# The causal table of a retention layer, multiplied inside PSUM on the two diagonal blocks

## The chip, the cores and the metric

One core of a Trainium2 chip runs the whole program. The metric is device time in microseconds, from one execution of the program; lower is better. One core holds TensorE (matmuls), VectorE, ScalarE, GpSimd and the queues that issue transfers; each works through its own list of instructions and waits on semaphores for the others.

## The reference, cut to what matters

A decoder layer of three stages over 32 sequences of 256 tokens and 512 features: self-attention, retention over a second input, and a layer of eight experts with one chosen for each sequence; each is added to its input and normalised. The change lies in the second stage:

```
q, k, v = heads of (query @ W_Q, ctx @ W_K, ctx @ W_V)        # 16 heads of 32
q, k = xpos(q, downscale=False), xpos(k, downscale=True)      # rotated by position
sim = einsum('bhnd,bhsd->bhns', q, k) * decay_mask            # gamma ** (n - s) for s <= n, else 0
ret = einsum('bhns,bhsd->bhnd', sim, v)
ret = (ret - mean) / sqrt(var + eps)                          # per head
out = (ret * silu(query @ g_w.T + g_b)) @ out_w.T + out_b
```

## The kernel before, in words

The three stages run one after the other (self_attention, retention, experts), each over the 32 sequences. In retention the decay is taken out of the scores: gamma to the power of the distance is split into a factor for the query's position and one for the key's, so that the scores of a head need only a table of zeros and ones for causality.

**A pass and its slots.** One pass of `step` handles one sequence and has 16 slots, one for each head. In the same slots it projects, rotates and turns the next sequence and normalises and unites the one before. Every engine has its own `step` with the same slots, and the order of its instructions within a slot is written out by hand; semaphores tie the engines together. The first call has no sequence before it, the last two have no next sequence to project.

**Scores of a head.** TensorE (`scores`, lines 1225 and 1226) writes the transposed scores of head s into one of two PSUM banks (`SB[s % 2]`), 128 partitions by 384 columns: keys 0 to 127 against all 256 queries, then keys 128 to 255 against queries 128 to 255. So columns 0 to 127 and 256 to 383 are the two diagonal blocks; the block between them lies wholly below the diagonal and its part of the table is all ones.

**From scores to operands.** Products of full precision are made of three matmuls over high and low parts, so a head's scores go through three instructions:

- VectorE, `causal_scores` (line 1076): scores times the table `mtab` into the SBUF buffer `sim`, all 384 columns. It waits for the scores and, as there is one `sim`, for its own low part of the head before.
- ScalarE, `sim_hi` (line 964): the high part `sT_hi`, a copy of `sim` rounded to the matmul's format.
- VectorE, `sim_lo` (line 1084): the low part `sT_lo`, `sim` minus `sT_hi`.

`values` (line 1230 on) then multiplies by the values; it waits for the low part (line 1232).

**Order within slot s.** VectorE: low part of head s-1, the causal product of head s, then what the slot has of other work: the low part of a value projection (line 1080), a rotation (lines 1053 to 1059, its last step an addition of two SBUF buffers), turned queries and keys (line 1063), normalising (line 1096), residual and statistics. ScalarE: the high part of head s, then copies out of PSUM (line 970), the high parts of values (949) or turned queries and keys (945); in slot 10 it takes the two high parts of the normed output (line 980) first. TensorE: value products of head s-2, a wait for the causal product of head s-2 (which frees the bank that head s writes), the scores of head s, and then a projection, transposes or the union with the output weights:

```
                        values(e, b[1], h, s % 2)
                    if here:
                        if s % C == 0:
                            pe.wait_ge(s_stack[s // C], STACK * (i + 1))
                        if prev or s >= 2:
                            pe.wait_ge(s_dec, g - 1)
                        scores(s)
```

GpSimd decays the keys, gates the result, makes the heads' reciprocal roots (line 881), spreads them over 1024 columns (line 883), adds the output bias to the residual (line 894), takes low parts of the normed output (889) and splits the second input. Transfers are issued by SyncE: the rows of queries and keys are stacked through six copies for each quarter of the heads.

Of the kernel before, what the change touches and what calls it, by code (L numbers as in the profile page):

```python
# [18 lines left out]
F32 = mybir.dt.float32  # L19
# [3 lines left out]
ACT = mybir.ActivationFunctionType  # L23
ALU = mybir.AluOpType
AX = mybir.AxisListType

P = 128
# [30 lines left out]
def before(hj, par):  # L58

    return (hj, 0) if par else (hj - 1, 1)  # L60
# [608 lines left out]
def retention(nc, sems, NB, x1, ctxT, wT, g_b, out_b, tables, ident, x2):  # L669
# [3 lines left out]
    with ExitStack() as ctx:  # L673
        def sb(name, shape, dt=F32):
            return ctx.enter_context(nc.sbuf_tensor("r_" + name, shape, dt))

        def bank(name):
            return ctx.enter_context(nc.psum_tensor("r_" + name, [P, 512], F32))

        def sem(name):  # L680
            return sems.enter_context(nc.semaphore("r_" + name))
# [3 lines left out]
        idf = sb("idf", [P, P])  # L685
        qtab = sb("qtab", [P, TT, 3, S // 2])
        ktab = sb("ktab", [P, TT, 3, S // 2])
        mtab = sb("mtab", [P, 3 * P])
        dtab = sb("dtab", [P, 3, TT, HEADS])
        sel = sb("sel", [P, C, HEADS])  # L690
        gcol = sb("gcol", [P, C])
# [19 lines left out]
        gate = sb("gate", [P, 2, C, T])  # L711

        q_rot = gate[:].rearrange("p b c t -> p b (c t)").rearrange("p b (k d) -> p b k d", k=TT)
        sim = sb("sim", [P, 3 * P])
        sT_hi = sb("sT_hi", [P, 2, 3 * P], F32R)
        sT_lo = sb("sT_lo", [P, 2, 3 * P], F32R)
        oT_hi = sb("oT_hi", [P, C, T], F32R)
# [14 lines left out]
        SB = [bank(f"scores{k}") for k in range(2)]  # L732
# [8 lines left out]
        s = {n: sem(n) for n in names.split()}  # L741
# [197 lines left out]
        def _(act):  # L939
# [21 lines left out]

            def sim_hi(g, k):
                act.wait_ge(s_dec, g + 1)
                act.activation(sT_hi[:, k], sim[:], ACT.Copy).then_inc(s_shi, 1)  # L964

            def out(hj, par, p):

# [64 lines left out]
        def _(dve):  # L1032
# [36 lines left out]
                dve.tensor_tensor(xT_lo[:, :, ts], VB[t][:].rearrange("p (c t) -> p c t", c=C),  # L1069
                                  xT_hi[:, :, ts].bitcast(F32), ALU.subtract).then_inc(s_xlo, 1)  # L1070

            def causal_scores(g, k, guard):
                dve.wait_ge(s_sc, g + 1)
                if guard:
                    dve.wait_ge(s_slo, g)
                dve.tensor_tensor(sim[:], SB[k][:, 0:3 * P], mtab[:], ALU.mult).then_inc(s_dec, 1)  # L1076

            def value_lo(hj, par, t):
                dve.wait_ge(s_vhi, 2 * (2 * hj + par) + t + 1)
# [1 line left out]

            def sim_lo(g, k):
                dve.wait_ge(s_shi, g + 1)
                dve.tensor_tensor(sT_lo[:, k], sim[:], sT_hi[:, k].bitcast(F32), ALU.subtract).then_inc(s_slo, 1)  # L1084

            def var_decay(hj, par):
                dve.wait_ge(s_var, 2 * hj + par + 1)
# [29 lines left out]
            def step(hj, par, prev, here, proj):  # L1117
                i = 2 * hj + par
                for s in range(HEADS):
                    if (prev or s >= 1) and (here or s < 1):  # L1120
                        sim_lo(16 * i + s - 1, (s - 1) % 2)
                    if prev and s == 4:
                        var_decay(*before(hj, par))
                    if here:
                        causal_scores(16 * i + s, s % 2, prev or s >= 1)
                    if proj:
                        n = after(hj, par)
                        if s - 1 in V_SLOTS:
                            value_lo(*n, V_SLOTS.index(s - 1))
                        if s - 1 in K_SLOTS:  # L1130
                            rotate(*n, K_SLOTS.index(s - 1), True)
                        if s - 1 == X_SLOT:
                            x_lo(*n, 0)
                            x_lo(*n, 1)
                        if s - 1 in Q_SLOTS:
                            rotate(*n, 2 + Q_SLOTS.index(s - 1), prev)
                        if s - 1 in TURN_SLOTS:
                            turned_lo(*n, TURN_SLOTS.index(s - 1))
                    if prev:
                        b = before(hj, par)  # L1140
                        if s == 9:
                            normalise(*b, 0)
                            normalise(*b, 1)
                        if s - 1 in U_SLOTS:
                            residual(*b, U_SLOTS.index(s - 1))
                        if s - 2 in U_SLOTS:
                            finish(*b, U_SLOTS.index(s - 2))
# [38 lines left out]
        def _(pe):  # L1186
# [78 lines left out]
            def step(hj, par, prev, here, proj):  # L1265
                i = 2 * hj + par
                nxt = after(hj, par)
                n = i + 1
                for s in range(HEADS if here else 14):
                    g = 16 * i + s  # L1270
                    if (prev or s >= 2) and (here or s < 2):
                        e, b, h = earlier(hj, par, s, 2)
                        if h == 0:
                            pe.wait_ge(s_vlo, 2 * (2 * b[0] + b[1]) + 2)
                        if h % 2 == 0 and (prev or h >= 4):
                            pe.wait_ge(s_ret, 8 * (2 * b[0] + b[1]) + h // 2 - 1)
                        values(e, b[1], h, s % 2)
                    if here:
                        if s % C == 0:
                            pe.wait_ge(s_stack[s // C], STACK * (i + 1))  # L1280
                        if prev or s >= 2:
                            pe.wait_ge(s_dec, g - 1)
                        scores(s)

                    if proj:
                        if s in K_SLOTS:
                            t = K_SLOTS.index(s)
                            if t == 0:
                                pe.wait_ge(s_ctlo, C * (n + 1))
                            pe.wait_ge(s_gate, 2 * i + t + 1)  # L1290
                            project(t, ct_hi, ct_lo, WK, s_k)
                        if s == X_SLOT:
                            for t in range(TT):
                                pe.wait_ge(s_qklo, 4 * i + 3 + t)
                                turn_x(*nxt, t)
                        if s in Q_SLOTS:
                            t = Q_SLOTS.index(s)
                            pe.wait_ge(s_xlo, 2 * n + t + 1)
                            pe.wait_ge(s_rot, 4 * n + 1 + t)
                            project(t, xT_hi, xT_lo, WQ, s_q)  # L1300
                        if s in V_SLOTS:
                            t = V_SLOTS.index(s)
                            pe.wait_ge(s_rot, 4 * n + 3 + t)
                            project(t, ct_hi, ct_lo, WV, s_v)
                        if s in TURN_SLOTS:
                            c = TURN_SLOTS.index(s)
                            if c >= 2:
                                pe.wait_ge(s_qklo, 4 * n + c - 1)
                            elif prev:
                                pe.wait_ge(s_norm, 2 * i - 1 + c)  # L1310
                            turn_qk(*nxt, c)
                    if prev:
                        b = before(hj, par)
                        if s == 3:
                            if proj:
                                pe.wait_ge(s_xlo, 2 * n + 2)
                            elif here:
                                pe.wait_ge(s_qklo, 4 * i + 4)
                            else:
                                pe.wait_ge(s_norm, 2 * i - 2)  # L1320
                            variances(*b)
                        if s == 8:
                            turn_rstd(*b)
                        if s in U_SLOTS:
                            t = U_SLOTS.index(s)
                            if proj:
                                pe.wait_ge(s_vlo, 2 * n + 2)
                            elif here:
                                pe.wait_ge(s_gate, 2 * i + t + 1)
                            else:  # L1330
                                pe.wait_ge(s_res, 2 * i - 3 + t)
                            unite(*b, t)
                    if proj and s in GATE_SLOTS:
                        k = GATE_SLOTS.index(s)
                        if prev:
                            pe.wait_ge(s_res, 2 * i - 1 + k)
                        else:
                            pe.wait_ge(s_vlo, 2 * n + 2)
                        project_gate(k)
# [456 lines left out]
def shape_tables(np):  # L1796

    f = np.float32
    t = {"ident": np.eye(P, dtype=f), "iota": np.arange(EXPERTS, dtype=f)[None]}
    above = np.arange(P)[None] > np.arange(P)[:, None]  # L1800
    t["causal"] = np.tile(np.where(above, f(NEG), f(0)), (1, 2))
    t["mask"] = np.concatenate([above | np.eye(P, dtype=bool), np.ones((P, P), bool), above | np.eye(P, dtype=bool)], 1).astype(f)
    pos = np.arange(T)[:, None]
    base = (np.arange(0, S, 2) + 0.4 * S) / (1.4 * S)
    scale = base[None] ** ((pos - T // 2) / 512.0)
# [65 lines left out]
```

## Time and profile before

| what | value |
|---|---|
| three runs, us | 4508.33, 4512.54 (median), 4520.43 |
| profiled execution: its span, us | 4507.4 |
| TensorE, busy share of the span | 92% |
| VectorE | 70% |
| ScalarE | 57% |
| GpSimd | 50% |
| mean granted TensorE clock | 0.981 of full speed |

The span runs from the first to the last instruction of one profiled execution, and no separate time of that execution is shown; it is 5.1 us below the median of the three runs. Retention fills the span from about 1700 to 3370 us; its 512 heads are 512 instructions of each of the lines 1076, 964 and 1084. In a timeline, "start us, us" are an instruction's start and duration, and a bracket gives the engine's idle time just before it and what released it. Matmuls overlap, and their ends are modelled, so a wait of TensorE can hide in a longer first matmul.

### The profile page before, as it was taken

To read this page: it belongs to the slowest core of one execution; us is meant where nothing else is said; L and a number is where in the kernel's file an instruction comes from. 1 tells how busy PE (TensorE), PEld (TensorE's weight loads), DVE (VectorE), ACT (ScalarE), POOL (GpSimd) and SP (SyncE) were. 2 spreads that over 40 slices of the span, in tenths; PEclk is the share of its full clock that TensorE was granted. 3 is DMA by queue.
4 is the path that set the end of the run, shared out by engine and by line. 5 is a ranking of instruction groups with operands and counts; after the bars stand their busy time and mean duration, and the time that the engine had idled before them with its cause. 6 is when DMAs were issued, how large, how long until landed. Compare 5 with 4: busy or idle time off the path is not lost. (4 is left out here: it accounts for less than half of the span.)

```text
span 4507.4 us, 86784 instructions
## 1 busy us (share of the span) xinstructions
PE 4159.7 (92%) x27584; PEld 3681.6 (82%) x27584; DVE 3176.2 (70%) x6946; ACT 2588.4 (57%) x7152; POOL 2253.5 (50%) x2334
## 2 busy tenths in 40 slices
PE   5999999999999968999999999999977999999998
PEld 4888888888888857888888888888867888888887
DVE  5888888888888877777777777777754444444444
ACT  4777777777777744344444444444426666666665
POOL 5565556556555523445545455454543444444443
PEclk9999999999999989999999999999978999999999
DMA  3433443344334333344433444334422111111111
GB/s 108 105 84 84 107 102 84 89 111 94 84 95 112 86 91 108 94 115 111 97 96 93 115 111 98 95 94 115 110 56 79 40 42 35 38 41 37 35 41 37
DMA packets 156250, 379.41 MB, mean 84 GB/s; under 512 B 32213, under 2 KB 36949, under 8 KB 154389
## 3 DMA queue, kind: packets, MB, share of 16 engines
q1 hardware_dynamic: 156196, 378.75, 33.1%
q8 instruction: 28, 0.46, 0.0%
q14 instruction: 26, 0.21, 0.0%
HBM read 126.97 MB, written 50.86 MB: 39 GB/s over the span
## 5 line engine op out<-in xcount | busy, mean ns | idle before, releaser
L1613 DVE TENSOR_TENSOR e_diff<-e_recon_bank,e_xT 128x512 f32<-128x512 f32 x512 | 331.3, 686 | 595.9 <-PE e_recon_bank L47 588.8
L964 ACT ACTIVATE r_sT_hi<-r_sim 128x384 fp32r<-128x384 f32 x512 | 268.6, 525 | 790.2 <-DVE r_sim L1076 789.5
L1565 ACT ACTIVATE e_diff<-e_diff,e_dcol 128x256 f32<-128x256 f32 x1024 | 508.5, 498 | 220.7 <-DVE e_diff L1613 220.7
L1076 DVE TENSOR_TENSOR r_sim<-r_scores,r_mtab 128x384 f32<-128x384 f32 x512 | 285.6, 558 | 294.9 <-PE r_scores L1226 260.2
L1084 DVE TENSOR_TENSOR r_sT_lo<-r_sim,r_sT_hi 128x384 fp32r<-128x384 f32 x512 | 387.5, 757 | 65.6 <-ACT r_sT_hi L964 63.7
L373 ACT ACTIVATE a_prob<-a_scores,a_nmax 128x256 f32<-128x256 f32 x512 | 242.0, 473 | 289.2 <-DVE a_nmax L435 289.1
L442 DVE TENSOR_SCALAR a_prob<-a_prob,a_rden 128x256 f32<-128x256 f32 (+1 forms) x1024 | 394.4, 426 | 18.1
L45 PE MATMUL a_proj<-a_w_hi,a_xt_hi 128*128 128x512 f32 x768 | 322.6, 420 | 75.0 <-DVE a_w_lo L524 32.1
L307 POOL TENSOR_TENSOR a_rstd<-a_var,a_power 128x16 f32<-128x16 f32 x128 | 373.1, 2915 | 10.0
L1528 POOL TENSOR_TENSOR e_h_hi<-e_h,e_ones 128x256 fp32r<-128x256 f32 x256 | 159.3, 622 | 415.6 <-ACT e_h L1558 415.6
L45 PE MATMUL r_out<-r_sT_hi,r_v_hi 128*128 128x256 f32 (+1 forms) x1024 | 281.5, 275 | 79.0 <-DVE r_sT_lo L1084 77.7
L45 PE MATMUL e_recon_bank<-e_h_hi,e_dec_hi 128*128 128x256 f32 x1024 | 294.5, 288 | 35.4 <-POOL e_h_lo L1530 35.3
L45 PE MATMUL a_out<-a_pT_hi,a_v_hi 128*128 128x256 f32 (+1 forms) x1024 | 290.6, 284 | 31.0 <-DVE a_oT_lo L452 18.5
L47 PE MATMUL a_proj<-a_w_hi,a_xt_lo 128*128 128x512 f32 x768 | 305.4, 398 | 0.0
L46 PE MATMUL a_proj<-a_w_lo,a_xt_hi 128*128 128x512 f32 x768 | 305.4, 398 | 0.0
L434 DVE TENSOR_REDUCE a_nmax<-a_scores 128x1 f32<-128x256 f32 x512 | 215.3, 421 | 125.5 <-PE a_scores L566 119.7
L380 ACT ACTIVATE a_pT_hi<-a_probT 128x384 fp32r<-128x384 f32 x512 | 249.1, 486 | 94.4 <-PE a_probT L572 87.6
L45 PE MATMUL e_enc_bank<-e_xT_hi,e_enc_hi 128*128 128x256 f32 x1024 | 291.5, 285 | 5.5 <-DVE e_enc_lo L1688 5.5
L46 PE MATMUL r_out<-r_sT_lo,r_v_hi 128*128 128x256 f32 (+1 forms) x1024 | 288.7, 282 | 0.0
L47 PE MATMUL r_out<-r_sT_hi,r_v_lo 128*128 128x256 f32 (+1 forms) x1024 | 287.4, 281 | 0.0
L47 PE MATMUL a_out<-a_pT_hi,a_v_lo 128*128 128x256 f32 (+1 forms) x1024 | 286.7, 280 | 0.0
L46 PE MATMUL e_enc_bank<-e_xT_lo,e_enc_hi 128*128 128x256 f32 x1024 | 285.1, 278 | 0.0
(215 smaller groups left out, 15116.0 us busy)
## 6 DMA issues: line engine op xcount, KB each, us to landing
a_stack<-a_qkT_hi SPq DMA_DIRECT2D x512, 128.0 KB, 2.5
r_stack<-r_qkT_hi SPq DMA_DIRECT2D x512, 128.0 KB, 2.4
r_xbuf<-x SPq DMA_DIRECT2D x65, 512.0 KB, 7.2
a_stack<-a_qkT_lo SPq DMA_DIRECT2D x256, 128.0 KB, 2.5
r_stack<-r_qkT_lo SPq DMA_DIRECT2D x256, 128.0 KB, 2.4
a_xt_raw<-xT SPq DMA_DIRECT2D x33, 512.0 KB, 6.3
r_ct_raw<-ctxT SPq DMA_DIRECT2D x33, 512.0 KB, 7.1
a_xtok<-x SPq DMA_DIRECT2D x32, 512.0 KB, 7.3
```

Of the source, the lines that this page charges most:

```text
L45: pe.matmul(out, ah, wh, start=start and c == 0, stop=False, skip_group_check=True)
L46: pe.matmul(out, ah, wl, start=False, stop=False, skip_group_check=True)
L47: last = pe.matmul(out, al, wh, start=False, stop=stop and c == n - 1, skip_group_check=True)
L307: pool.tensor_tensor(rstd[:, g], var[:, g], power[:, 0:HEADS], ALU.pow).then_inc(s_rstd, 1)
L373: act.activation(prob[:, slot, 0:2 * P], SB[slot % 2][:, 0:2 * P], ACT.Exp, bias=nmax[:, slot, 1:2], accum_out=den[:, slot, 1:2])
L380: act.activation(pT_hi[:, k], PT[k][:, 0:3 * P], ACT.Copy).then_inc(s_phi, 1)
L442: last = dve.tensor_scalar(prob[:, slot, cs], prob[:, slot, cs], rden[:, slot, t:t + 1], None, ALU.mult)
L964: act.activation(sT_hi[:, k], sim[:], ACT.Copy).then_inc(s_shi, 1)
L1076: dve.tensor_tensor(sim[:], SB[k][:, 0:3 * P], mtab[:], ALU.mult).then_inc(s_dec, 1)
L1084: dve.tensor_tensor(sT_lo[:, k], sim[:], sT_hi[:, k].bitcast(F32), ALU.subtract).then_inc(s_slo, 1)
L1565: last = act.activation(diff[:, k, c * T:(c + 1) * T], diff[:, k, c * T:(c + 1) * T], ACT.Square, bias=dcol[:, at:at + 1], accum_out=sq[:, ...
L1613: dve.tensor_tensor(diff[:, k], RB[k][:], xT[:, par, 2 * k:2 * k + 2].rearrange("p c t -> p (c t)"), ALU.subtract).then_inc(s_diff, 1)
```

## The change

The table is multiplied in place in the scores' PSUM bank, on columns 0 to 127 and 256 to 383 alone, with one 128-column table used for both. ScalarE and VectorE take the high and the low part from the bank. The buffer `sim` and two thirds of the table go, and so does VectorE's wait for its own low part. TensorE, before it writes the scores of head s, waits for the low part of head s-2 instead of the causal product.

```diff
--- before.py
+++ after.py
@@ -685,7 +685,7 @@
         idf = sb("idf", [P, P])
         qtab = sb("qtab", [P, TT, 3, S // 2])
         ktab = sb("ktab", [P, TT, 3, S // 2])
-        mtab = sb("mtab", [P, 3 * P])
+        mtab = sb("mtab", [P, P])
         dtab = sb("dtab", [P, 3, TT, HEADS])
         sel = sb("sel", [P, C, HEADS])
         gcol = sb("gcol", [P, C])
@@ -711,7 +711,6 @@
         gate = sb("gate", [P, 2, C, T])
 
         q_rot = gate[:].rearrange("p b c t -> p b (c t)").rearrange("p b (k d) -> p b k d", k=TT)
-        sim = sb("sim", [P, 3 * P])
         sT_hi = sb("sT_hi", [P, 2, 3 * P], F32R)
         sT_lo = sb("sT_lo", [P, 2, 3 * P], F32R)
         oT_hi = sb("oT_hi", [P, C, T], F32R)
@@ -961,7 +960,7 @@
 
             def sim_hi(g, k):
                 act.wait_ge(s_dec, g + 1)
-                act.activation(sT_hi[:, k], sim[:], ACT.Copy).then_inc(s_shi, 1)
+                act.activation(sT_hi[:, k], SB[k][:, 0:3 * P], ACT.Copy).then_inc(s_shi, 1)
 
             def out(hj, par, p):
 
@@ -1069,11 +1068,11 @@
                 dve.tensor_tensor(xT_lo[:, :, ts], VB[t][:].rearrange("p (c t) -> p c t", c=C),
                                   xT_hi[:, :, ts].bitcast(F32), ALU.subtract).then_inc(s_xlo, 1)
 
-            def causal_scores(g, k, guard):
+            def causal_scores(g, k):
+
+                diagonal = SB[k][:, 0:3 * P].rearrange("p (b t) -> p b t", t=P)[:, 0:3:2]
                 dve.wait_ge(s_sc, g + 1)
-                if guard:
-                    dve.wait_ge(s_slo, g)
-                dve.tensor_tensor(sim[:], SB[k][:, 0:3 * P], mtab[:], ALU.mult).then_inc(s_dec, 1)
+                dve.tensor_tensor(diagonal, diagonal, mtab[:].unsqueeze(1).broadcast_to([P, 2, P]), ALU.mult).then_inc(s_dec, 1)
 
             def value_lo(hj, par, t):
                 dve.wait_ge(s_vhi, 2 * (2 * hj + par) + t + 1)
@@ -1081,7 +1080,7 @@
 
             def sim_lo(g, k):
                 dve.wait_ge(s_shi, g + 1)
-                dve.tensor_tensor(sT_lo[:, k], sim[:], sT_hi[:, k].bitcast(F32), ALU.subtract).then_inc(s_slo, 1)
+                dve.tensor_tensor(sT_lo[:, k], SB[k][:, 0:3 * P], sT_hi[:, k].bitcast(F32), ALU.subtract).then_inc(s_slo, 1)
 
             def var_decay(hj, par):
                 dve.wait_ge(s_var, 2 * hj + par + 1)
@@ -1122,7 +1121,7 @@
                     if prev and s == 4:
                         var_decay(*before(hj, par))
                     if here:
-                        causal_scores(16 * i + s, s % 2, prev or s >= 1)
+                        causal_scores(16 * i + s, s % 2)
                     if proj:
                         n = after(hj, par)
                         if s - 1 in V_SLOTS:
@@ -1279,7 +1278,7 @@
                         if s % C == 0:
                             pe.wait_ge(s_stack[s // C], STACK * (i + 1))
                         if prev or s >= 2:
-                            pe.wait_ge(s_dec, g - 1)
+                            pe.wait_ge(s_slo, g - 1)
                         scores(s)
 
                     if proj:
@@ -1799,7 +1798,7 @@
     t = {"ident": np.eye(P, dtype=f), "iota": np.arange(EXPERTS, dtype=f)[None]}
     above = np.arange(P)[None] > np.arange(P)[:, None]
     t["causal"] = np.tile(np.where(above, f(NEG), f(0)), (1, 2))
-    t["mask"] = np.concatenate([above | np.eye(P, dtype=bool), np.ones((P, P), bool), above | np.eye(P, dtype=bool)], 1).astype(f)
+    t["mask"] = (above | np.eye(P, dtype=bool)).astype(f)
     pos = np.arange(T)[:, None]
     base = (np.arange(0, S, 2) + 0.4 * S) / (1.4 * S)
     scale = base[None] ** ((pos - T // 2) / 512.0)
```

## Rows read from the trace of the kernel before

**Rows 1.** Windows, retention: busy PE, PEld, DVE, ACT, POOL; clock, DMA, GB/s
```profile
2000.00:2400.00 400.00, 382.65 (x2507) 343.99 (x2506) 305.58 (x525) 166.44 (x314) 203.60 (x174) 1.00 0.43 103
```

**Rows 2.** Costliest groups, TensorE: busy us, mean ns, idle before and its releaser
```profile
L45 PE MATMUL r_out<-r_sT_hi,r_v_hi 128*128 128x256 f32 (+1 forms) x1024 | 281.5, 275 | 79.0 <-DVE r_sT_lo L1084 77.7
```

**Rows 3.** VectorE: groups (busy us, mean ns), then tiles (min/median/max ns)
```profile
L1084 DVE TENSOR_TENSOR r_sT_lo<-r_sim,r_sT_hi 128x384 fp32r<-128x384 f32 x512 | 387.5, 757 | 65.6 <-ACT r_sT_hi L964 63.7
...
L1076 DVE TENSOR_TENSOR r_sim<-r_scores,r_mtab 128x384 f32<-128x384 f32 x512 | 285.6, 558 | 294.9 <-PE r_scores L1226 260.2
...
L447 DVE TENSOR_TENSOR a_pT_lo<-a_probT,a_pT_hi 128x384 fp32r<-128x384 f32 x512 | 279.8, 547 | 3.8 <-ACT a_pT_hi L380 1.8
...
L1084 DVE TENSOR_TENSOR r_sT_lo<-r_sim,r_sT_hi x512: 523/558/2708, 1722.9 to 3347.4; 128x384 fp32r<-128x384 f32 x171
...
L1063 DVE TENSOR_TENSOR r_qkT_lo<-r_norm,r_qkT_hi x128: 673/680/693, 1711.5 to 3295.6; 128x512 fp32r<-128x512 f32 x128
...
L1056 DVE TENSOR_TENSOR r_rot<-r_proj,r_ktab x64: 412/415/416, 1690.2 to 3261.9; 128x256 f32<-128x256 f32 x64
```

**Rows 4.** Timeline, VectorE, slots 6 to 12 of one pass: start, duration
```profile
2403.45 0.81 DVE L1059 TENSOR_TENSOR r_gate<-r_gate,r_rot 128x512 f32<-128x512 f32 x1
2404.19 2.71 DVE L1084 TENSOR_TENSOR r_sT_lo<-r_sim,r_sT_hi 128x384 fp32r<-128x384 f32 x1
2407.00 0.56 DVE L1076 TENSOR_TENSOR r_sim<-r_scores,r_mtab 128x384 f32<-128x384 f32 x1
2407.48 0.68 DVE L1080 TENSOR_TENSOR r_v_lo<-r_proj,r_v_hi 128x512 fp32r<-128x512 f32 x1
2408.15 0.56 DVE L1084 TENSOR_TENSOR r_sT_lo<-r_sim,r_sT_hi 128x384 fp32r<-128x384 f32 x1
...
2414.87 0.82 DVE L1084 TENSOR_TENSOR r_sT_lo<-r_sim,r_sT_hi 128x384 fp32r<-128x384 f32 x1
...
2416.27 0.68 DVE L1063 TENSOR_TENSOR r_qkT_lo<-r_norm,r_qkT_hi 128x512 fp32r<-128x512 f32 x1
```

**Rows 5.** Timeline, GpSimd, same pass
```profile
2401.81 1.91 POOL L883 TENSOR_TENSOR r_rsq<-r_root,r_dtab 128x1024 f32<-128x1024 f32 x1
2403.68 2.80 POOL L894 TENSOR_TENSOR r_xbuf<-r_xbuf,r_obias 128x1024 f32<-128x1024 f32 x1
```

**Rows 6.** Timeline, TensorE, same pass; last row: slot 8 of the next
```profile
2404.79 0.22 PE L1226 MATMUL r_scores<-r_stack 96*128 96x128 f32 x1
2406.95 0.39 PE L45 MATMUL r_out<-r_sT_hi,r_v_hi 128*128 128x256 f32 x1 [1.94 <-DVE r_sT_lo L1084]
...
2408.76 0.38 PE L45 MATMUL r_out<-r_sT_hi,r_v_hi 128*128 128x256 f32 x1
...
2415.74 0.38 PE L45 MATMUL r_out<-r_sT_hi,r_v_hi 128*128 128x256 f32 x1 [0.35 <-DVE r_sT_lo L1084]
...
2417.00 0.44 PE L1218 MATMUL r_norm<-r_idf,r_gate 128*128 128x128 f32 x2
...
2457.99 0.39 PE L45 MATMUL r_out<-r_sT_hi,r_v_hi 128*128 128x256 f32 x1 [1.94 <-DVE r_sT_lo L1084]
```

**Rows 7.** Groups, ScalarE: from SBUF, from PSUM, to SBUF, in PSUM
```profile
L964 ACT ACTIVATE r_sT_hi<-r_sim 128x384 fp32r<-128x384 f32 x512 | 268.6, 525 | 790.2 <-DVE r_sim L1076 789.5
...
L380 ACT ACTIVATE a_pT_hi<-a_probT 128x384 fp32r<-128x384 f32 x512 | 249.1, 486 | 94.4 <-PE a_probT L572 87.6
...
L349 ACT ACTIVATE a_qkn<-a_proj 128x512 f32<-128x512 f32 x128 | 76.3, 596 | 21.3 <-PE a_proj L47 21.3
...
L351 ACT ACTIVATE a_proj<-a_proj 128x512 f32<-128x512 f32 x128 | 74.5, 582 | 4.1
```

**Rows 8.** Timeline, ScalarE, slots 10 and 11 of the same pass
```profile
2413.28 1.14 ACT L980 ACTIVATE r_oT_hi<-r_ret 128x512 fp32r<-128x512 f32 x2
2414.32 0.52 ACT L964 ACTIVATE r_sT_hi<-r_sim 128x384 fp32r<-128x384 f32 x1
...
2415.48 0.60 ACT L945 ACTIVATE r_qkT_hi<-r_norm 128x512 fp32r<-128x512 f32 x1
```

## What the change will do to the time

> **What bounds the kernel now.** I read the windows first. Inside retention TensorE is busy 382.65 of 400 us, VectorE 305.58 and ScalarE 166.44 [rows 1]. So TensorE sets the pace there, and only its idle time, some 4%, can be won back. Next the costliest groups: almost all of that idle time stands ahead of one kind of matmul, the first of a head's value products, 79.0 us in all, and 77.7 of it is released by the low part of the scores, line 1084 [rows 2]. Third, what that line does: its median is 558 ns, its longest 2708, its mean 757. The same subtraction with its first input in PSUM never stretches: line 1063 stays between 673 and 693 ns for 512 columns [rows 3]. The stretched ones need an explanation, and the timeline of one pass gives it. In slot 7 line 1084 starts at 2404.19 and takes 2.71 us, until 2406.90. GpSimd's bias addition (line 894) runs from 2403.68 to 2406.48, and VectorE finishes 0.42 us after it, about as if it had begun only then [rows 4, 5]. TensorE idles 1.94 us and goes on at 2406.95, 0.05 us after VectorE [rows 6]. A smaller stall of the kind is at 2415.74: 0.35 us, with line 1084 at 0.82 instead of 0.56 [rows 4, 6].
>
> The timeline repeats this in each full pass: two stalls, 1.94 and 0.35 us (2.29 together), in 30 passes, which makes 68.7 of the 77.7 us; the other 9.0 lie in the first pass and in the last steps, where no next batch is projected.
>
> **The change part by part.**
>
> *The causal product.* 512 instructions of 384 columns (558 ns, line 1076) become 512 of 256 columns. The nearest row is line 1056: PSUM times a table in SBUF, 256 columns, 415 ns [rows 3]. What no row of VectorE shows is a result written to PSUM, in place. ScalarE does that on line 351: 582 ns against 596 when it writes SBUF (line 349) [rows 7]; so the lower bound is 400. The upper bound takes reading and writing of the bank in turn: 128 columns cost 558 - 415 = 143 ns, so 256 columns streamed a second time add 286, 700 in all. I take 415, the nearest row. It saves 0.14 us a head.
>
> *The high part.* ScalarE now reads PSUM: line 380, the same shape from PSUM, takes 486 ns against 525 on line 964 [rows 7]. 0.04 us a head saved.
>
> *The low part.* Line 1084 reads one input from SBUF instead of two. Nearest row: line 447, the same 384 columns with the first input in PSUM, 547 ns in 512 instructions [rows 3]. I take 555 for all 512, against 757: 0.20 us a head, and nearly all of it in the few stretched ones. The Trainium skill has a rule against this step: "VectorE: DVE Perf Modes", section "The TRN2 errata", gives a fixed cost of 120 cycles to an instruction that reads PSUM and 58 to one that reads SBUF, at 0.96 GHz. As an estimate from that page the low part would grow by 62 cycles, 0.065 us, and the 74 us forecast below would shrink by some 4. The rows decide otherwise: 547 from PSUM stands beside a median of 558 from SBUF [rows 3], so the sum holds no such term.
>
> *VectorE's guard* (wait for its own low part of the head before) goes. In the rows the product starts at 2407.00, 0.10 us after the low part ended at 2406.90, while two instructions without a wait between them overlap a little: 2407.00 + 0.56 is 2407.56, and the next starts at 2407.48 [rows 4]. Up to 0.18 us a head on VectorE; on the path only in the last steps.
>
> *TensorE's wait* for the product of head s-2 becomes one for its low part, since the bank is read longer. Cost nothing: the value products of head s-2, just ahead in the same slot, wait on the same semaphore for the same count. What is queued behind it (the scores, then a projection) already stood behind that. The cover is lost only if somebody moves the value products back.
>
> *The table's load* is 128 KB smaller, once, ahead of the loop, with its landing covered by weight preparation: 0. No other DMA, GpSimd instruction or queue is moved.
>
> *Replay of one pass.* The rotation's addition ahead of the low part (line 1059, two SBUF inputs) stays blocked as now: it is issued at 2403.45 under GpSimd's line 883, which ends at 2403.72, and takes 0.81 [rows 4, 5]. The shorter instructions in front bring its issue at most some 0.4 us forward, still under line 883, so its end stays. The low part of head 6 then runs 2404.19 to 2404.75, and TensorE, whose previous matmul ends at 2404.79 + 0.22 = 2405.01, doesn't wait. Late next is head 7: its scores end at 2405.01, product 2405.06 to 2405.48, high part to 2406.00, VectorE meanwhile has the value's low part (0.68) until 2406.08, low part 2406.00 to 2406.56, TensorE at 2406.61. In the rows that start is 2408.76, again 0.05 after VectorE's 2408.15 + 0.56 [rows 4, 6]. Gained so far: 2.15 us. The second place: ScalarE's two high parts of the normed output (1.14 us from 2413.28) move by 2.15 with TensorE to 2411.13; the high part of the scores follows from 2412.17 to 2412.66, the low part runs to 2413.25, against 2414.87 + 0.82 = 2415.69 [rows 4, 8]: 2.44 gained. Then ScalarE's output copy and the turned high part (0.64 and 0.60, until 2413.90) and VectorE's turned low part (0.68) release the transposes at about 2414.65, where the rows have 2417.00, 0.05 after 2416.27 + 0.68 [rows 4, 6, 8]: 2.35. So ScalarE gives a little back; I take 2.3 us a pass.
>
> 30 passes by 2.3 us are 69. Of the 9.0 us outside them I take a bit over half, 5: there the stretched low parts vanish and the chain per head gets shorter, but others of these waits are for residual and normalising work that stays on VectorE. Sum 74 us. Against the profiled span of 4507.4 that is 4433.4; the median of the runs is 5.1 above that span, so 4438.
>
> **The rivals.**
>
> 1. *The hold-up passes to the rotation's addition: no gain.* It has two SBUF inputs too. If GpSimd's line 894 got in ahead of it, it would wait until 2406.48, end near 2407.04 and let the low part of head 6 end at 2407.52, 0.62 later than today; the shorter chain of head 7 and the second place give that back, and the time stays at about 4507. For it: line 1059 is stretched today. Against it: issued behind line 883 it ran before line 894 was through [rows 4, 5], and it will be issued earlier. The Trainium skill ("SBUF — State Buffer", section "SBUF: two separate sides") says that VectorE's second port pair is shared with GpSimd and that the one who starts first keeps it for a whole instruction; the 2.71 us beside line 894 agree with that.
>
> 2. *In place is dear, but not decisive.* A product of 0.7 to 1.2 us lengthens the chain of head 7 by 0.3 to 0.8 us. The gain falls to between 1.5 and 2.0 us a pass, 45 to 60 us with a little from the end: 4448 to 4465.
>
> 3. *In place is so dear that VectorE becomes the bound: slower.* Place: line 1076. VectorE is busy 305.58 of 400 us [rows 1], 39.0 us in a pass of 51.0 (2406.95 to 2457.99, [rows 6]). The terms above take 16 x (0.14 + 0.20) = 5.4 off, leaving 33.6; it outgrows the pass of today when each product costs (51.0 - 33.6) / 16 = 1.1 us more than 415 ns, so from 1.5 us on. At 1.7 us a pass takes 54.2, and 31 passes are some 99 us slower: 4612. For it: no row has VectorE writing PSUM. Against it: ScalarE in place pays nothing [rows 7].
>
> 4. *The change doesn't do what it says: line 1084 stays long beside GpSimd even with its first input in PSUM.* Against: line 1063's longest of 693 ns [rows 3]. Only the shorter products and high parts remain; time about 4500.
>
> **How the numbers follow.** A measurement of this kernel can tell some 0.3% (13.5 us) from no change. Forecast as replayed 0.82, rival 1 0.05, rival 2 0.09, rival 3 0.03, rival 4 0.01. Faster: 0.82 + 0.09 = 0.91; same: rivals 1 and 4, 0.06; slower 0.03. Lower end: all stalls vanish, 2.6 us a pass with the hidden ones, 78, and the whole 9.0: 87 off, with the runs' own spread of some 5, 4420. Upper end: rival 2 at its upper end, 4464. That leaves out rivals 1, 3 and 4 and the tails.
>
> **What would show it.** Line 1084 near 555 ns with its longest under 0.7; the product near 415 (400 to 700); line 964 near 486; passes, counted between neighbouring value products after slot 8, of 48.7 us instead of 51.0; the waits of value products on the low part from 77.7 to under 15 us, small ones in slots 9 and 12. The rotation's additions still stretch. Wrong would be a 2 us idle of TensorE in slot 8 with another releaser, a product above 0.7 us, or a wait on the new semaphore ahead of the scores.

## The result, and the profile after

The kernel after takes 4431.91 us (median of four runs, 4429.64 to 4432.29) against 4513.49 for the kernel before in the same comparison: a ratio of 0.9814, 95% interval 0.9802 to 0.9826, or 81.6 us less. The forecast was 4438, the range 4420 to 4464. The profiled span went from 4507.4 to 4427.8 us: 79.6 less.

Costliest groups of the kernel after; behind the bar stand busy us, mean ns and the idle time before them. Lines have moved by one: 1075 is the causal product, 963 the high part, 1083 the low part.

```profile
L963 ACT ACTIVATE r_sT_hi<-r_scores 128x384 fp32r<-128x384 f32 x512 | 251.4, 491 | 696.3 <-DVE r_scores L1075 696.3
...
L1075 DVE TENSOR_TENSOR r_scores<-r_scores,r_mtab 128x256 f32<-128x256 f32 x512 | 219.7, 429 | 379.0 <-PE r_scores L1225 379.0
...
L1083 DVE TENSOR_TENSOR r_sT_lo<-r_scores,r_sT_hi 128x384 fp32r<-128x384 f32 x512 | 282.2, 551 | 68.6 <-ACT r_sT_hi L963 65.2
...
L45 PE MATMUL r_out<-r_sT_hi,r_v_hi 128*128 128x256 f32 (+1 forms) x1024 | 278.1, 272 | 10.3 <-DVE r_sT_lo L1083 4.9
```

TensorE's wait on the low part is 4.9 us where it was 77.7 [rows 2], and with all other gaps TensorE's idle time there is 10.3 us where it was 79.0. The low part's mean fell from 757 to 551 ns, and its spread is gone, as its tile view says (minimum, median, maximum), against 523/558/2708 in [rows 3]:

```profile
L1083 DVE TENSOR_TENSOR r_sT_lo<-r_scores,r_sT_hi x512: 524/551/559, 1720.7 to 3265.8; 128x384 fp32r<-128x384 f32 x171
```

The windows of 400 us in retention (busy PE, PEld, DVE, ACT, POOL): TensorE rose from 382.65 to 397.66 and VectorE fell from 305.58 to 268.43 [rows 1].

```profile
2000.00:2400.00 400.00, 397.66 (x2633) 358.44 (x2632) 268.43 (x547) 166.17 (x328) 199.33 (x180) 1.00 0.46 111
```

The timelines of one pass, from slot 6 to slot 12, show what took the place of the 2.71 us. VectorE:

```profile
2416.86 1.22 DVE L1058 TENSOR_TENSOR r_gate<-r_gate,r_rot 128x512 f32<-128x512 f32 x1
2418.00 0.55 DVE L1083 TENSOR_TENSOR r_sT_lo<-r_scores,r_sT_hi 128x384 fp32r<-128x384 f32 x1
2418.86 0.43 DVE L1075 TENSOR_TENSOR r_scores<-r_scores,r_mtab 128x256 f32<-128x256 f32 x1 [0.32 <-PE r_scores L1225]
2419.20 0.68 DVE L1079 TENSOR_TENSOR r_v_lo<-r_proj,r_v_hi 128x512 fp32r<-128x512 f32 x1
2419.86 0.56 DVE L1083 TENSOR_TENSOR r_sT_lo<-r_scores,r_sT_hi 128x384 fp32r<-128x384 f32 x1
...
2426.54 0.56 DVE L1083 TENSOR_TENSOR r_sT_lo<-r_scores,r_sT_hi 128x384 fp32r<-128x384 f32 x1 [0.16 <-ACT r_sT_hi L963]
```

GpSimd:

```profile
2415.63 1.91 POOL L882 TENSOR_TENSOR r_rsq<-r_root,r_dtab 128x1024 f32<-128x1024 f32 x1
2417.49 2.83 POOL L893 TENSOR_TENSOR r_xbuf<-r_xbuf,r_obias 128x1024 f32<-128x1024 f32 x1
```

TensorE:

```profile
2418.60 0.22 PE L1225 MATMUL r_scores<-r_stack 96*128 96x128 f32 x1
2418.66 0.33 PE L45 MATMUL r_out<-r_sT_hi,r_v_hi 128*128 128x256 f32 x1
...
2420.47 0.38 PE L45 MATMUL r_out<-r_sT_hi,r_v_hi 128*128 128x256 f32 x1
...
2427.25 0.38 PE L45 MATMUL r_out<-r_sT_hi,r_v_hi 128*128 128x256 f32 x1
...
2428.52 0.44 PE L1217 MATMUL r_norm<-r_idf,r_gate 128*128 128x128 f32 x2 [0.15 <-DVE r_qkT_lo L1062]
```

The low part of head 6 starts at 2418.00, while the bias addition is under way (2417.49 to 2420.32), and takes 0.55 us all the same. The rotation's addition, still with two SBUF inputs, takes 1.22 us: it is issued earlier than before (0.81 in [rows 4]) while line 882 is running, and ends 0.54 us after that line (2418.08 against 2417.54), as it did behind line 883 before (2404.26 against 2403.72, [rows 4, 5]). TensorE's value products of head 6 start at 2418.66 without a wait. Those of head 7 start at 2420.47, 0.05 us after 2419.86 + 0.56, so they still hang on VectorE. The idle that is left in such a pass is some 0.3 us (2.34 us in the 400 of the window, a little over eight passes): 0.15 behind the turned low part, and as much at the old second stall, where the low part ends at 2426.54 + 0.56 = 2427.10 and the value products start at 2427.25.

Where the time came from: the eight transposes of the reciprocal roots mark each full pass once. First and last of them in the kernel after, from the timeline of TensorE:

```profile
1784.23 1.06 PE L1254 MATMUL r_norm<-r_idf,r_rsq 128*128 128x128 f32 x8
...
3200.38 1.05 PE L1254 MATMUL r_norm<-r_idf,r_rsq 128*128 128x128 f32 x8
```

and in the kernel before:

```profile
1790.08 1.06 PE L1255 MATMUL r_norm<-r_idf,r_rsq 128*128 128x128 f32 x8
...
3277.60 1.06 PE L1255 MATMUL r_norm<-r_idf,r_rsq 128*128 128x128 f32 x8
```

Between them lie 29 passes: 1487.52 us before, 1416.15 after, 71.4 less. An ordinary pass went from 51.08 to 48.80 us, 2.28 less, which makes 66.1; the other 5.3 are passes longer than ordinary: before there are seven in this execution (51.4 to 53.1 us, 6.2 us above the ordinary ones in all), after only the first (49.74 us, 0.9 above). From the first low part to the last the heads take 1624.5 us before and 1545.1 after, 79.4 less, so the first passes and the end gave 8.0.

### The profile page after: what moved, and what is told of

Same layout as the page of the kernel before. It is cut to its first block and busy times, and to the rows that moved or that the text cites. A ratio compares the mean times of both kernels' runs of the same rounds, so it can differ in the third digit from the quotient of the medians.

```text
span 4427.8 us, 86273 instructions
## 1 busy us (share of the span) xinstructions
PE 4148.8 (94%) x27584; PEld 3674.1 (83%) x27584; DVE 2984.5 (67%) x6946; ACT 2561.1 (58%) x7152; POOL 2201.1 (50%) x2334
## 3 DMA queue, kind: packets, MB, share of 16 engines
HBM read 126.84 MB, written 50.86 MB: 40 GB/s over the span
## 5 line engine op out<-in xcount | busy, mean ns | idle before, releaser
L963 ACT ACTIVATE r_sT_hi<-r_scores 128x384 fp32r<-128x384 f32 x512 | 251.4, 491 | 696.3 <-DVE r_scores L1075 696.3
L1075 DVE TENSOR_TENSOR r_scores<-r_scores,r_mtab 128x256 f32<-128x256 f32 x512 | 219.7, 429 | 379.0 <-PE r_scores L1225 379.0
L1083 DVE TENSOR_TENSOR r_sT_lo<-r_scores,r_sT_hi 128x384 fp32r<-128x384 f32 x512 | 282.2, 551 | 68.6 <-ACT r_sT_hi L963 65.2
L45 PE MATMUL r_out<-r_sT_hi,r_v_hi 128*128 128x256 f32 (+1 forms) x1024 | 278.1, 272 | 10.3 <-DVE r_sT_lo L1083 4.9
```

Of the source, the lines that this page charges most:

```text
L45: pe.matmul(out, ah, wh, start=start and c == 0, stop=False, skip_group_check=True)
L963: act.activation(sT_hi[:, k], SB[k][:, 0:3 * P], ACT.Copy).then_inc(s_shi, 1)
L1075: dve.tensor_tensor(diagonal, diagonal, mtab[:].unsqueeze(1).broadcast_to([P, 2, P]), ALU.mult).then_inc(s_dec, 1)
L1083: dve.tensor_tensor(sT_lo[:, k], SB[k][:, 0:3 * P], sT_hi[:, k].bitcast(F32), ALU.subtract).then_inc(s_slo, 1)
```

## The experiments

Theory A is the prediction's: the low part, with two inputs in SBUF, is held up by one GpSimd instruction. Theory B is its rival: the shorter instructions and the dropped wait of VectorE make the gain. Beside the first four kernels the kernel before stood at 4511.93 us, beside the other four at 4517.45.

**The kernel before without GpSimd's bias addition**

```diff
-                pool.tensor_tensor(xr, xr, obias[:].unsqueeze(1).broadcast_to([P, TT, D]), ALU.add).then_inc(s_biased, 1)
+                pool.sem_inc(s_biased, 1)
```

> The kernel before, without GpSimd's addition of the output bias (line 894): that bias is left out, the semaphore is raised all the same. Theory A (the low part, with two inputs in SBUF, is held up by this one GpSimd instruction): the 2.7 us instances of the low part go, the stall of 1.94 us in slot 8 with them, and head 7 is ready about 1.95 us earlier; the stall of 0.35 us in slot 12, beside other GpSimd work, stays. 30 passes by 1.95 are 58, with the longer passes that follow a stall some 63: about 4450 us, 4440 to 4462. Theory B (the shorter instructions and the dropped guard of VectorE make the gain, whatever GpSimd does): no change, about 4513, and another wait in slot 8.

Measured 4444.35 us, ratio 0.9846 (0.983 to 0.9863). Its costliest groups:

```profile
L45 PE MATMUL r_out<-r_sT_hi,r_v_hi 128*128 128x256 f32 (+1 forms) x1024 | 278.7, 272 | 20.6 <-DVE r_sT_lo L1084 19.4 <-ACT r_ret L970 1.2
```

Nothing of VectorE was changed, and 58 of the 77.7 us of stalls are gone. Its ordinary pass is 49.14 us, 1.94 less than before, beside the 1.95 expected. The second stall is still there, in the timeline of TensorE:

```profile
2376.45 1.05 PE L1255 MATMUL r_norm<-r_idf,r_rsq 128*128 128x128 f32 x8
2384.47 0.39 PE L45 MATMUL r_out<-r_sT_hi,r_v_hi 128*128 128x256 f32 x1 [0.34 <-DVE r_sT_lo L1084]
```

**The narrower product alone**

```diff
+            pool.memset(sim[:], 0.0).then_inc(s_power, 1)
...
-                dve.tensor_tensor(sim[:], SB[k][:, 0:3 * P], mtab[:], ALU.mult).then_inc(s_dec, 1)
+                def diagonal(ap):
+                    return ap.rearrange("p (b t) -> p b t", t=P)[:, 0:3:2]
+                dve.tensor_tensor(diagonal(sim[:]), diagonal(SB[k][:, 0:3 * P]), diagonal(mtab[:]), ALU.mult).then_inc(s_dec, 1)
```

> The kernel before, with the causal product on the two diagonal blocks alone, still written to the SBUF buffer, whose middle block stays at the zeros it is set to once: the scores of keys 0 to 127 against queries 128 to 255 are left out. The product should take 415 ns instead of 558. Theory A: the low part is held up as before, the stall of 1.94 us stays, and 0.14 us a pass is saved in the chain of head 7: 30 by 0.14 is 4, about 4508, 4500 to 4513. Theory B: 512 by 0.14 is 73 us of VectorE, a good part of which would show: 4440 to 4480.

Measured 4504.27 us, ratio 0.9988 (0.9979 to 0.9998). Groups:

```profile
L45 PE MATMUL r_out<-r_sT_hi,r_v_hi 128*128 128x256 f32 (+1 forms) x1024 | 282.3, 276 | 78.1 <-DVE r_sT_lo L1087 77.3 <-ACT r_ret L971 0.8
...
L1079 DVE TENSOR_TENSOR r_sim<-r_scores,r_mtab 128x256 f32<-128x256 f32 x512 | 217.6, 425 | 340.8 <-PE r_scores L1230 312.5 <-DVE r_sT_lo L1087 4.2
```

68 us of VectorE's work are gone (285.6 to 217.6), the stalls stand at 77.3 us, and the time moves by some 0.1%. The shorter product is not where the gain comes from.

**The full width, in place**

```diff
-                dve.tensor_tensor(diagonal, diagonal, mtab[:].unsqueeze(1).broadcast_to([P, 2, P]), ALU.mult).then_inc(s_dec, 1)
+                dve.tensor_tensor(SB[k][:, 0:3 * P], SB[k][:, 0:3 * P], mtab[:], ALU.mult).then_inc(s_dec, 1)
...
```

> The kernel after, with the table on all 384 columns, in place in PSUM. The product should take 433 + 143 = 576 ns. Theory A: the low part still reads one input from PSUM, so no stall comes back; the chain of head 7 is up to 0.14 us longer, at most 4 us in 30 passes: 4432 to 4438. Theory B: 512 by 0.14 is 73 us of VectorE come back in good part: 4460 to 4500.

Measured 4431.9 us, ratio 0.9821 (0.9805 to 0.9838): the same as the kernel after, with passes of 48.9 us. The product, from the groups:

```profile
L1074 DVE TENSOR_TENSOR r_scores<-r_scores,r_mtab 128x384 f32<-128x384 f32 x512 | 288.0, 563 | 332.1 <-PE r_scores L1224 327.6
```

563 ns in PSUM against 558 into SBUF [rows 3]. The narrower table could have been left out of the change.

**The low part from SBUF again, all else kept**

```diff
+        still = sb("still", [P, 3 * P])
...
+            pool.memset(still[:], 0.0).then_inc(s_power, 1)
...
-                dve.tensor_tensor(sT_lo[:, k], SB[k][:, 0:3 * P], sT_hi[:, k].bitcast(F32), ALU.subtract).then_inc(s_slo, 1)
+                dve.tensor_tensor(sT_lo[:, k], still[:], sT_hi[:, k].bitcast(F32), ALU.subtract).then_inc(s_slo, 1)
```

> The kernel after, with the low part's first input taken from an SBUF buffer that is set to zero once: the low parts are left out in effect, each is minus the high part, the instruction's shape stays. Everything else of the change is kept (two blocks, in place, no guard, the later wait of TensorE). Theory A: the low part is held up beside line 894 again, the stall of about 1.9 us in slot 8 is back; the shorter product, high part and missing guard save some 0.4 us of it and the second stall 0.1: 30 by 0.5 off the time before is 15, with 2 at the end some 4495, 4482 to 4508. Theory B: as the kernel after, about 4432, as all shorter instructions are kept.

Measured 4505.61 us, ratio 0.9984 (0.9975 to 0.9994): nearly the whole gain is gone with one operand. VectorE and GpSimd in the timelines:

```profile
2349.21 2.70 DVE L1085 TENSOR_TENSOR r_sT_lo<-r_still,r_sT_hi 128x384 fp32r<-128x384 f32 x1
```

```profile
2348.70 2.80 POOL L895 TENSOR_TENSOR r_xbuf<-r_xbuf,r_obias 128x1024 f32<-128x1024 f32 x1
```

The kernel lies at the slow end of what was expected. Its ordinary pass is 50.86 us, 0.22 less than before where 0.5 was expected, and 15 of its passes are longer (below). The shorter chain of head 7 brings little: its value products follow those of head 6 by 1.79 us (2455.22 to 2457.01) where the kernel before has 1.81, as TensorE's own work fills that time; the next experiment shows it.

**Two SBUF buffers, no guard**

```diff
-        sim = sb("sim", [P, 3 * P])
+        sim = sb("sim", [P, 2, 3 * P])
...
-                if guard:
-                    dve.wait_ge(s_slo, g)
-                dve.tensor_tensor(sim[:], SB[k][:, 0:3 * P], mtab[:], ALU.mult).then_inc(s_dec, 1)
+                dve.tensor_tensor(sim[:, k], SB[k][:, 0:3 * P], mtab[:], ALU.mult).then_inc(s_dec, 1)
...
```

> The kernel before with two SBUF buffers for the masked scores, used in turn, so that VectorE's guard (the wait for its own low part) goes, and nothing else. Theory A: the stall in slot 8 stays, as the low part still has two inputs in SBUF; at most 0.18 us a pass, and as TensorE's own work fills the 1.8 us between its value products of heads 6 and 7, nearer to nothing: 4505 to 4513. Theory B (the single buffer and its guard make the gain): 4432 to 4460.

Measured 4511.68 us, ratio 0.9986 (0.9977 to 0.9996); the stalls are 75.0 us, the ordinary pass 50.90, 0.18 less than before. TensorE and VectorE in the timelines of one pass:

```profile
2456.83 0.38 PE L45 MATMUL r_out<-r_sT_hi,r_v_hi 128*128 128x256 f32 x1 [1.94 <-DVE r_sT_lo L1082]
...
2458.61 0.36 PE L45 MATMUL r_out<-r_sT_hi,r_v_hi 128*128 128x256 f32 x1
...
2465.57 0.39 PE L45 MATMUL r_out<-r_sT_hi,r_v_hi 128*128 128x256 f32 x1 [0.34 <-DVE r_sT_lo L1082]
...
2466.68 0.44 PE L1216 MATMUL r_norm<-r_idf,r_gate 128*128 128x128 f32 x2
```

```profile
2457.84 0.56 DVE L1082 TENSOR_TENSOR r_sT_lo<-r_sim,r_sT_hi 128x384 fp32r<-128x384 f32 x1
...
2464.70 0.81 DVE L1082 TENSOR_TENSOR r_sT_lo<-r_sim,r_sT_hi 128x384 fp32r<-128x384 f32 x1
2465.43 0.55 DVE L1074 TENSOR_TENSOR r_sim<-r_scores,r_mtab 128x384 f32<-128x384 f32 x1
```

At head 7 the expectation "nearer to nothing" held: its low part is done at 2458.40, 0.21 us ahead of the value products, and these follow those of head 6 by 1.78 us instead of 1.81, TensorE's own work. The guard's price lies at the second stall: from the value products there to the transposes behind them it is 1.11 us (2465.57 to 2466.68) where the kernel before has 1.26 (2415.74 to 2417.00, [rows 6]). These transposes wait for a turned low part, and ahead of that stands a product, which now starts 0.08 us before the low part ends (2465.51). In the kernel before it started 0.10 us after that end (2415.69):

```profile
2415.79 0.56 DVE L1076 TENSOR_TENSOR r_sim<-r_scores,r_mtab 128x384 f32<-128x384 f32 x1
```

**The kernel after without the bias addition**

```diff
-                pool.tensor_tensor(xr, xr, obias[:].unsqueeze(1).broadcast_to([P, TT, D]), ALU.add).then_inc(s_biased, 1)
+                pool.sem_inc(s_biased, 1)
```

> The kernel after without line 893 of GpSimd (the addition of the output bias, which is left out; its semaphore is raised all the same). Together with the kernel before, the kernel after and the kernel before without that addition it makes a table of two by two. Theory A: the low part meets no GpSimd instruction any more, so leaving this one out gains nothing: 4428 to 4434. Theory B (the two gains are independent and add up): another 60 us less, about 4370.

Measured 4431.38 us, ratio 0.9809 (0.9793 to 0.9826). The table of two by two:

| | bias addition on GpSimd | without it |
|---|---|---|
| low part from two SBUF inputs | 4511.93 | 4444.35 |
| low part from PSUM and SBUF | 4431.91 | 4431.38 |

The medians come from separate comparisons, beside which the kernel before stood at 4511.93 to 4517.45. Leaving the addition out gains 68 us where the low part has two SBUF inputs and nothing that can be measured where it has one: what this addition cost, the change removes whole. The change gives 13 us more (4444.35 to 4431.38). Of these, 10 lie in the ordinary passes (49.14 to 48.80 us), where the second stall, beside other GpSimd work, shrinks from 0.34 to 0.15.

**The bias addition a little later, in the kernel before**

```diff
                         if s == 9:
+                            if here:
+                                pool.wait_ge(s_slo, 16 * i + 8)
                             add_bias(*b)
```

> The kernel before, with nothing left out, but GpSimd's addition of the output bias waits for the low part of head 7 in the same pass, so that it runs beside slots 8 and 9, where each low part has some microseconds of slack. Theory A: the 2.7 us low part of head 6 goes, another low part is stretched in its place, without TensorE waiting for it: near the kernel without that addition, 4440 to 4465. Theory B: no change, about 4512.

Measured 4453.63 us, ratio 0.9859 (0.9843 to 0.9876). VectorE and GpSimd in the timelines:

```profile
2430.31 1.72 DVE L1086 TENSOR_TENSOR r_sT_lo<-r_sim,r_sT_hi 128x384 fp32r<-128x384 f32 x1 [0.59 <-ACT r_sT_hi L966]
```

```profile
2429.22 2.40 POOL L894 TENSOR_TENSOR r_xbuf<-r_xbuf,r_obias 128x1024 f32<-128x1024 f32 x1 [3.20 <-DVE r_sT_lo L1086]
```

The low part of head 8 is held up instead, for 1.72 us, and TensorE's waits on the low part fall to 9.7 us; passes are 49.2 to 49.5 us. Once a pass TensorE waits instead some 0.3 us for ScalarE's copy out of PSUM (line 972, 10.4 us in 31 waits). One wait on GpSimd, with all the work kept, gives most of the gain: it matters where the hold-up falls, not that there is one.

**The kernel after without TensorE's own wait**

```diff
-                        if prev or s >= 2:
-                            pe.wait_ge(s_slo, g - 1)
                         scores(s)
```

> The kernel after without TensorE's wait for the low part ahead of the scores, which the value products just ahead have already waited for. If that wait costs nothing: as the kernel after, 4429 to 4435, passes of 48.8 us. If a wait already fulfilled costs TensorE time in each of 512 slots: up to 0.05 us each, 25 us less, about 4407.

Measured 4432.1 us, ratio 0.981 (0.9794 to 0.9826), passes of 48.80 us: the wait that the change adds costs nothing that can be measured.

No kernel here is faster than the one after by more than the runs' spread. With TensorE busy for 397.66 of 400 us, a full pass is nearly all TensorE's own work.

## Why the prediction held, and where it was off

- *The cause* held: two SBUF inputs beside GpSimd. Three experiments show it from both sides (without the GpSimd instruction, with it later, and with the second SBUF input put back). The Trainium skill says the same in "SBUF — State Buffer", section "Who interferes with whom": VectorE instructions with two SBUF inputs contend with GpSimd instructions that read SBUF, those with at most one do not, outside certain performance modes. The runs agree: 559 ns is the longest low part of the kernel after, 2708 that of before.
- *The product* was taken at 415 ns (400 to 700) and measured 429; of these 14 ns more, 10 are there without writing PSUM too, as the narrower product into SBUF takes 425. The high part was taken at 486 and measured 491, the low part at 555 and measured 551.
- *The Trainium skill's rule* of 62 more cycles for an instruction that reads PSUM ("VectorE: DVE Perf Modes", section "The TRN2 errata") was weighed and left out of the sum; 551 ns from PSUM beside 558 from SBUF show no such cost in this form, and the measurement decides.
- *TensorE's wait* at nothing: held.
- *The guard*: "up to 0.18 us a head on VectorE; on the path only in the last steps". The second half missed: without the guard the pass of the kernel before is 0.18 us shorter, most of it at the transposes behind the second stall, which hang on VectorE.
- *The replay*: 2.3 us a pass forecast, 2.28 measured; 48.7 forecast, 48.80 measured. Counted from the scores ahead (2404.79 in [rows 6], 2418.60 after), it had the value products of head 7 at 1.82 us, the end of the low part at the second stall at 8.46 and the transposes behind it at 9.86; the kernel after has 1.87, 8.50 and 9.92. In the first of these two misses cancel, and that is luck: the value products of head 6 start 0.06 us after those scores instead of 0.22, and those of head 7 follow 1.81 us later instead of 1.60. The replay had only VectorE's chain between the two, and TensorE's own work there takes 1.78. ScalarE and VectorE did become the next limit around slots 11 and 12, with two waits of 0.15 us. Outside the 29 passes, the forecast's 5 and one more pass of 2.3 make 7.3; the runs show 8.0.
- *The rivals*: the hold-up did not pass to the rotation's addition in a way that TensorE sees (its 1.22 us end 0.54 us after line 882, as before; line 893, which the profile shows from 2417.49 on, did not hold it), the product in place stayed far below the 0.7 us from which rival 2 begins, and the low part did leave the contention.
- *The term left out*: the sum multiplied the ordinary pass by 30. Before had longer passes, and 5.3 us of them went too. Of the 79.6 us by spans 74 were forecast, and the missing 5.6 are about this.

The longer passes come with the granted clock. In the kernel with the low part from SBUF, windows around a stall (the columns as above, then the clock):

```profile
2348.00:2352.00 4.00, 2.07 (x14) 1.69 (x13) 3.97 (x4) 0.60 (x1) 3.50 (x2) 1.00 0.20 45
2352.00:2356.00 4.00, 4.00 (x22) 4.00 (x22) 2.36 (x5) 1.57 (x3) 0.00 (x0) 0.57 0.67 152
```

and TensorE in its timeline:

```profile
2351.97 0.38 PE L45 MATMUL r_out<-r_sT_hi,r_v_hi 128*128 128x256 f32 x1 [1.93 <-DVE r_sT_lo L1085]
...
2353.34 1.93 PE L1257 MATMUL r_norm<-r_idf,r_rsq 128*128 128x128 f32 x8
```

TensorE idles for 1.93 us, and in the next 4 us it has 0.57 of full speed on average, most of it at the lower of its levels, 1.2 GHz instead of 2.4. The eight transposes take 1.93 us instead of 1.05, and the pass from them to the next ones (2353.34 to 2405.42) is 52.08 us long instead of 50.86. The clock falls at 8 of the 30 stalls of this length in this kernel, at 4 in the kernel before, and at 7 and 8 in the other two experiments that keep the stall; after most of them nothing of the kind follows. These four kernels have 7 to 15 longer passes among the 29, as one slow stretch can reach over the mark between two passes. The six kernels without the stall have none behind the first pass, though the kernel before without the bias addition and the one with it later differ from before on GpSimd alone. That fits the stall as the cause. What decides at which stall the clock falls is open, and so is why the kernels differ in how many there are.

## What to carry to other kernels

A group whose longest instance is five times its median is not described by its mean: find in the timeline what runs beside the long ones, then ask whether one operand can come from elsewhere, or the other engine's instruction can run where a delay costs nothing. A saving counts only where TensorE waits: 68 us less VectorE work gave some 0.1%, one operand's place, put back with all else kept, cost 1.7% (4431.91 to 4505.61). And a stall costs a little more than its length where the clock falls behind it.

## What was not expected of the hardware

A product written in place in PSUM by VectorE costs on average only 4 to 5 ns more than one written to SBUF (429 against 425 ns for 256 columns, 563 against 558 for 384).

Not every GpSimd instruction holds VectorE up. In the kernel after, the rotation's addition (two SBUF inputs) ran in 0.69 us in the middle of line 880, GpSimd's power for the reciprocal roots. VectorE and GpSimd in the timelines:

```profile
2412.21 0.69 DVE L1058 TENSOR_TENSOR r_gate<-r_gate,r_rot 128x512 f32<-128x512 f32 x1
```

```profile
2410.11 5.44 POOL L880 TENSOR_TENSOR r_root<-r_veps,r_power 128x32 f32<-128x32 f32 x1
```

The kernel before shows it too: a low part with two SBUF inputs (2400.94, 0.56 us) ran in the midst of the same power (line 881, 2396.30 to 2401.74).

The Trainium skill ("SBUF — State Buffer", section "SBUF: two separate sides") has the port pair that VectorE and GpSimd share held for the whole of an instruction. That agrees with line 882 here (1.22 us) and with line 894 in the kernel before (2.71 us). It does not agree with this instruction of 32 columns, where the measurement decides.
